# An mLSTM cell in two 128-token chunks, with unrolled steps and a new order inside a step

**Profiler page.** One profiled execution on the slowest core, in us unless ns is written; L12 is line 12 of the kernel. 1 busy time (PEld: TensorE's weight loads), 2 busy tenths in 40 slices (PEclk: granted clock), 3 DMA queues, 4 the chain that ended last, 5 costly groups with the idle time before them and its releaser, 6 DMA issues.

```text
span 514.2 us, 9842 instructions
## 1 busy us (share of the span) xinstructions
PE 422.2 (82%) x3400; PEld 328.1 (64%) x3400; DVE 337.3 (66%) x761; ACT 253.3 (49%) x588; POOL 121.1 (24%) x181
## 2 busy tenths in 40 slices
PE   1881358479699799989998998999899989858667
PEld 1550246357587688677777876787788677647555
DVE  3756778864546686777787778786885745632455
ACT  1237897438366755575485558555742422221010
POOL 7320076550020420132041204110430222040010
PEclk9996555555558577968896899698778968977789
DMA  6732100204422803370363217133702441270200
GB/s 202 261 99 49 33 0 3 39 1 107 39 44 84 82 11 59 86 79 23 55 106 49 42 59 107 20 64 88 76 23 43 100 46 24 84 83 4 42 20 21
DMA packets 141263, 31.60 MB, mean 61 GB/s; under 512 B 123414, under 2 KB 139034, under 8 KB 141227
## 3 DMA queue, kind: packets, MB, share of 16 engines
q1 hardware_dynamic: 138682, 28.92, 31.6%
q10 hardware_dynamic: 2544, 2.23, 1.3%
HBM read 20.28 MB, written 10.72 MB: 60 GB/s over the span
## 4 chain that ended last, share of the span: by engine, by line
PE 58%; DMA 10%; ACT 10%; issue 8%; DVE 8%; SPq 3%; POOL 1%; DVEq 0%; ACTq 0%; POOLq 0%
PE w L1129 7%; PE w L1130 6%; PE w L1131 6%; PE bank_x L1129 6%; PE bank_x L1131 5%; PE bank_x L1130 5%; DMA q_grp<-q_dram 3%; DMA kv_all<-in_x 3%; SPq L473 2%; ACT k_parts L698 2%; DMA kv_dram<-kv_nat 2%; PE w L1293 2%; ACT q_parts L698 2%; PE bank_o L1267 2%; PE bank_m L1239 2%
## 5 line engine op out<-in xcount | busy, mean ns | idle before, releaser
L1114 DVE SCALAR_TENSOR_TENSOR work<-bank_x,gate,work 128x256 f32<-128x256 f32 x128 | 61.6, 481 | 32.1 <-PE bank_x L1131 29.1
L1129 PE MATMUL bank_x<-we_hi,h_hi 128*128 128x512 f32 x128 | 62.7, 490 | 0.0
L1130 PE MATMUL bank_x<-we_lo,h_hi 128*128 128x512 f32 x128 | 56.9, 445 | 0.0
L1131 PE MATMUL bank_x<-we_hi,h_lo 128*128 128x512 f32 x128 | 56.3, 440 | 0.0
L1035 DVE SCALAR_TENSOR_TENSOR cell<-bank_s,decay 128x384 f32<-128x384 f32 x64 | 35.6, 556 | 30.3 <-PE bank_s L1251 18.0
L698 ACT ACTIVATE q_parts<-qt_all 32x256 fp32r<-32x256 f32 (+1 forms) x128 | 53.0, 414 | 1.5
L698 ACT ACTIVATE k_parts<-ct_all 32x256 fp32r<-32x256 f32 (+1 forms) x128 | 52.8, 412 | 1.9
L632 POOL TENSOR_TENSOR gpw<-gmv 128x2 f32<-128x2 f32 x8 | 1.6, 196 | 176.2 <-issue 133.9
L786 ACT ACTIVATE decay<-bank_m,a_b 128x256 f32<-128x256 f32 x64 | 30.2, 472 | 24.0 <-PE bank_m L1244 23.4
L942 DVE TENSOR_TENSOR k_parts<-ct_all,k_parts 32x256 fp32r<-32x256 f32 x64 | 34.9, 545 | 4.4 <-ACT q_parts L698 2.5
L1249 PE MATMUL bank_s<-q_parts,k_parts 128*128 128x256 f32 x64 | 29.1, 455 | 9.6 <-DVE cell L1035 9.5
(11 more groups left out here) (232 smaller groups left out, 1192.9 us busy)
## 6 DMA issues: line engine op xcount, KB each, us to landing
kv_dram<-kv_nat SPq DMA_DIRECT2D x8, 512.0 KB, 2.8
kv_all<-kv_dram SPq DMA_DIRECT2D x64, 64.0 KB, 3.4
kv_all<-in_x SPq DMA_DIRECT2D x2, 1024.0 KB, 11.0
work<-in_L_ffn_We ACTq DMA_DIRECT2D x2, 1024.0 KB, 15.0
vals<-in_ctx SPq DMA_DIRECT2D x16, 128.0 KB, 3.0
work<-in_x SPq DMA_DIRECT2D x8, 256.0 KB, 2.7
q_dram<-q_nat SPq DMA_DIRECT2D x8, 256.0 KB, 2.1
q_grp<-q_dram SPq DMA_DIRECT2D x8, 256.0 KB, 5.8
```

The lines of the kernel that those rows point to most:

```text
L1114: dve.scalar_tensor_tensor(out=acc[:, j, :], in0=bank_x[k % 2][:, u * D:(u + 1) * D], scalar=gate[:, j, ex:ex + 1], in1=(base if ex == 0 e ...
L1129: pe.matmul(dst, a_hi, b_hi, start=start, stop=False, skip_group_check=True)
L1130: pe.matmul(dst, a_hi, b_lo, start=False, stop=False, skip_group_check=True)
L1131: return pe.matmul(dst, a_lo, b_hi, start=False, stop=stop, skip_group_check=True)
```

**Old kernel.**

| what | value |
| --- | --- |
| time, median of 3 runs | 517.14 us (514.78 to 518.21) |
| span of the profiled execution | 514.2 us |
| TensorE (PE) busy | 422.2 us, 82% |
| VectorE (DVE) busy | 337.3 us, 66% |
| ScalarE (ACT) busy | 253.3 us, 49% |
| GpSimd (POOL) busy | 121.1 us, 24% |
| stretch 60 to 80 us (first cell): PE, DVE, ACT busy; granted clock | 12.54, 15.65, 18.70 us; 0.50 |
| stretch 120 to 140 us: PE, DVE, ACT busy; granted clock | 14.97, 10.16, 12.74 us; 0.50 |
| stretch 253 to 299 us (a full step): PE, DVE, ACT busy; granted clock | 43.73, 35.91, 28.25 us; 0.85 |
| stretch 437 to 483 us (draining, no cell): PE, DVE, ACT busy; granted clock | 35.30, 20.15, 8.82 us; 0.85 |

**Reference program.**

```python
log_f = jax.nn.log_sigmoid(fg)
cs = jnp.cumsum(log_f, axis=1)
fg_mat = cs[:, :, None] - cs[:, None, :]
log_D = jnp.where(mask, fg_mat, -jnp.inf) + ig[:, None, :]   # mask: lower triangle, 256 x 256
max_log_D = jnp.max(log_D, axis=-1, keepdims=True)
D_mat = jnp.exp(log_D - max_log_D)
qk = jnp.einsum('hsd,htd->hst', qh, kh) / np.sqrt(DH)
C = qk * D_mat
normalizer = jnp.maximum(jnp.abs(C.sum(axis=-1, keepdims=True)), jnp.exp(-max_log_D))
h = jnp.einsum('hst,htd->hsd', C / (normalizer + EPS), vh)
...
x = x + tanh(g_xattn) * layernorm(h) * ln_scale
x = x + tanh(g_ffn) * ffn(layernorm(x))     # per-token attention over heads, then sum over e of gate_e * (h2 @ We[e])
```

**Patch.** The cell works with two chunks of 128 tokens: inside a chunk the masked products are computed as before in form, and the first chunk's effect on the second goes through a state (keys weighted with the gates, times values), one product for four heads at a time. The exponent's two rows are both added on TensorE (a_rows beside m_rows), so ScalarE's exponential takes 512 columns of four blocks at once. Queries and keys are no longer split; plain f32 products over 32 partitions replace the stacked ones. GpSimd scales and adds the state's part. All 11 steps are unrolled. The order of the pieces is new, and the splitting of expert weights, attention weights and biases is placed elsewhere.

```diff
-SLOTS = ["A_cell", "B_scores", "M0", "B_max", "X0", "A_x1", "B_shift", "M1", "X1", "B_split", "A_rms",
-         "B_values", "A_norm", "M2", "X2", "A_turn", "X3", "M3", "X4", "A_down", "B_o", "A_q", "X5",
-         "A_kv", "B_turn_o", "M4", "B_wo", "X6", "M5", "X7", "B_rms", "M6", "B_turn_h2", "M7", "B_gate",
-         "M8", "B_logits"]
+SLOTS = ["M_state", "M_exp0", "A_cell", "B_scores", "B_max", "M_qk0", "A_x1", "B_shift", "M_exp1", "X0", "B_split",
+         "A_rms", "M_qk1", "B_values", "A_norm", "X1", "M_out0", "A_turn", "X2", "M_out1", "X3", "A_down", "B_o",
+         "A_q", "X4", "A_kv", "B_turn_o", "X5", "B_wo", "X6", "X7", "B_rms", "B_turn_h2", "B_gate",
+         "B_logits"]
...
-            with eng.Fori(4, B - 1) as s:
-                run(s, True, True, True, True)
+            for s in range(B + 3):
+                run(s, s < B, 1 <= s <= B, 2 <= s <= B + 1, 3 <= s)
...
# GpSimd
+                            pool.tensor_copy(wg_b[:, :, :], wg_t[:, :, s::B]).then_inc(wg_ready, 1)
...
+                            pool.tensor_tensor(kw[:, :, :], vals[:, 0, :, 0:DH],
+                                               wg_b[:, 0, :].unsqueeze(2).to_broadcast([P, NH, DH]), ALU.mult)\
+                                .then_inc(kw_ready, 1)
                         if at(s, 0):
-                            for c in range(NC):
-                                pool.wait_ge(e_hi_ready, c + 1)
...
                             split_weights()
...
+                    if slot == "M_out1" and m:
+                        pool.wait_ge(o_evict, 2 * (s + 1))
+                        pool.tensor_tensor(off_v, off_v, wg_b[:, 1, :].unsqueeze(2).to_broadcast([P, NH, VW]), ALU.mult)\
+                            .then_inc(off_scaled, 1)
+                        pool.wait_ge(off_scaled, s + 1)
+                        pool.tensor_tensor(hm[:, 1, :, :], hm[:, 1, :, :], off_v, ALU.add).then_inc(cell_done, 1)
...
# ScalarE
-            def part_hi(b, h):
...
-                for dst, rows in ((k_parts, src), (k_parts, hi_lo), (q_parts, src), (q_parts, lo_hi)):
-                    ins = act.activation(dst[rows, h, :], (ct_all if dst is k_parts else qt_all)[src, c, cols],
-                                         ACT.Copy)
...
+            act.wait_ge(eload, 16 * NC)
+            for c in range(NC):
                 act.activation(we_hi[:, c, :], we_raw[:, c, :, :].rearrange("p e n -> p (e n)"), ACT.Copy)\
                    .then_inc(e_hi_ready, 1)
...
+                    if slot in ("M_exp0", "M_exp1") and m:
...
+                            act.activation(decay[:, hh, :], bank_pair[i][:, :], ACT.Exp, scale=-1.0).then_inc(d_ready, 1)
...
+                    if at(s, 0) and slot == "M_out1":
+                        split_weights()
...
# VectorE
-                dve.tensor_tensor(k_parts[lo_hi, h, :], ct_all[src, c, cols], f32(k_parts[src, h, :]), ALU.subtract)
-                dve.tensor_tensor(q_parts[hi_lo, h, :], qt_all[src, c, cols], f32(q_parts[src, h, :]), ALU.subtract)\
-                   .then_inc(qk_lo, 1)
...
+                            dve.scalar_tensor_tensor(out=cell[:, hh, :], in0=bank_pair[i][:, :], scalar=QSCALE,
+                                                     in1=decay[:, hh, :], op0=ALU.mult, op1=ALU.mult)\
+                               .then_inc(c_ready, 1)
...
# TensorE
+                    if slot == "M_state" and m:
...
+                            ins = pe.matmul(bank_o[:, c * HH * VW:(c + 1) * HH * VW], kw_v[:, c],
+                                            vals_v[:, 0, c].rearrange("p k e -> p (k e)"), start=True, stop=True)
...
+                    if slot in ("M_exp0", "M_exp1") and m:
...
+                                pe.matmul(bank_pair[i][:, j * NC * P:(j + 1) * NC * P], a_rows[0:SLOPE + 3, j * P:(j + 1) * P],
+                                          m_rows_v[0:SLOPE + 3, :, hh, j * P:(j + 1) * P], start=(j == 0), stop=False,
+                                          skip_group_check=True)
+                        for i in range(2):
+                            pe.matmul(bank_pair[i][:, :], ident_bf[:, :], mask4[:, :, :].rearrange("p k s -> p (k s)"),
+                                      start=False, stop=True, skip_group_check=True).then_inc(mb_ready, 1)
+                    if slot in ("M_qk0", "M_qk1") and m:
...
+                                ins = pe.matmul(bank_pair[i][:, n * P:(n + 1) * P], ct_all[rows, c, cols],
+                                                qt_all[rows, c, cols], start=(n == 0), stop=(n == NC * NJ - 1),
+                                                skip_group_check=True)
+                        ins.then_inc(s_ready, 1)
+                    if slot in ("M_out0", "M_out1") and m:
...
+                                pe.matmul(bank_o[:, (2 * n + i) * VW:(2 * n + i + 1) * VW], cell[:, hh, n * P:(n + 1) * P],
+                                          vals_v[:, j, c, hh, :], start=True, stop=True)
+                        for c in range(NC):
+                            ins = pe.matmul(bank_o[:, (8 + 2 * c) * VW:(10 + 2 * c) * VW],
+                                            qt_all[:, c, s * S + P:(s + 1) * S],
+                                            state[:, c, 2 * p:2 * p + 2, :].rearrange("p k e -> p (k e)"),
+                                            start=True, stop=True)
+                        ins.then_inc(pv_done, 1)
```

More of the change, by code:

```diff
@@ L91, in build @@
     VW = DH + 1
-    TRI = P + S
+    HH = P // DH
+    NPAIR = HH // 2
+    SLOPE = NH * 3
     GP = 32 + NH
@@ L158, in build @@
         ct_all = sb("ct_all", [P, NC, B * S])
-        a_t = sb("a_t", [P, NJ, R])
+        wg_t = sb("wg_t", [P, NJ, R])
         en_t = sb("en_t", [P, NJ, R])
         vals = sb("vals", [P, NJ, NH, VW])
[L165 to L170, removed]
+        m_rows = sb("m_rows", [32, NH, S], BF16)
+        a_rows = sb("a_rows", [32, S], BF16)
+        wg_b = sb("wg_b", [P, NJ, NH])
+        kw = sb("kw", [P, NH, DH])
+        state = sb("state", [P, NC, HH, VW])
+        decay = sb("decay", [P, HH, 512])
+        cell = sb("cell", [P, HH, 512])
         hm = sb("hm", [P, NJ, NH, VW])
+        off = sb("off", [P, NC, HH, VW])
         en_b = sb("en_b", [P, NJ, NH])
@@ L211, in flat @@
             return ap.rearrange("p a b -> p (a b)").bitcast(dt)
-        cb = [t[:, 0:NJ * D].rearrange("p (j d) -> p j d", j=NJ)
-              for t in (flat(cell[:, :, :]), flat(hm[:, :, :, :].rearrange("p j h e -> p j (h e)")))]
-        gw_raw = flat(decay[0:GP, :, :])
+        cb = [cell[:, i, :].rearrange("p (j d) -> p j d", j=NJ) for i in range(2)]
+        gw_raw = flat(decay[0:GP, :, :])[:, 0:3 * D]
         gw_kv = prob_hi[0:GP, :].bitcast(F32)
@@ L235, in build @@
         kv_grp = kv_all[:, :].rearrange("p (i t c) -> p i t c", i=NG, t=T8)
-        bias_row = kv_all[0:1, 0:6 * NB].bitcast(F32).rearrange("p (k n) -> p k n", k=3)
         x0 = NG * T8 * 4 * H - 2 * B * NJ * D
         x_all = kv_all[:, x0:].bitcast(F32).rearrange("p (b j d) -> p b j d", b=B, j=NJ)
[L239 to L245, removed]
+        rows0 = NG * T8 * 4 * H - 9 * 2 * S
+        assert rows0 >= x0
+        ig, fg, row_a, row_b, row_c, row_m, en_row, zeros, wg_row = (
+            kv_all[0:R, rows0 + 2 * k * S:rows0 + 2 * (k + 1) * S].bitcast(F32) for k in range(9))
+        neg_r = sb("neg_r", [R, 1])
+        bias_nat = sb("bias_nat", [H, 3 * H])
+        bias_tmp = sb("bias_tmp", [H, 2, 3 * H])
+        bias_part = sb("bias_part", [H, 3, 3 * H], BF16)
+        m_dram = nc.dram_tensor("m_dram", [6, R, S], BF16, kind="Internal").ap()
         q_dram = nc.dram_tensor("q_dram", [S, HD * 2 * H], F16, kind="Internal").ap()
@@ L370, in kv_part, with pair_cols @@
             return kv_nat[:, j, :, :].rearrange("p r (n l) -> p (r n) l", l=2)[:, :, part]
+        def pair_cols(hh):
+            return slice(hh * DH, (hh + 1) * DH)
+        hm_v = hm[:, :, :, :].rearrange("p j (c k) e -> p j c k e", c=NC)
+        vals_v = vals[:, :, :, :].rearrange("p j (c k) e -> p j c k e", c=NC)
+        kw_v = kw[:, :, :].rearrange("p (c k) e -> p c (k e)", c=NC)
+        m_rows_v = m_rows[:, :, :].rearrange("r (c k) s -> r c k s", c=NC)
+        off_v = off[:, :, :, :].rearrange("p c k e -> p (c k) e")
+        bank_pair = [bank_m, bank_s]
         block = es.enter_context(nc.Block())
@@ L436, in _, with run @@
                                  Wo.rearrange("(h d) n -> d h n", d=HD)[c * rows + r]).then_inc(woload, 16)
-            def run(s, m, a, b, x_on, more):
+            def run(s, m, a, b, x_on):
                 f, g, e = s - 1, s - 2, s - 3
@@ L444, in run @@
                     sp.wait_ge(bias_ready, 1)
-                    sp.dma_start(bias3[:, :], bias_part[:, :, :]).then_inc(bload, 16)
+                    for k in range(3):
+                        sp.dma_start(bias3[k:k + 1, 0:D].rearrange("a (r c) -> a r c", c=H),
+                                     bias_part[:, k, 0:H]).then_inc(bload, 16)
```

(89 more changed lines are left out.)

269 lines of the change are left out of this document (91 added, 178 removed).

**Estimate beforehand.** It took two segments of TensorE's program order, 29.6 us and a 14.4 us DRAM detour, to set a step. Full steps minus 3 us, start about minus 10, draining steps minus 2: 517 less 15, 502 us, range 480 to 524.

**Effect.** The kernel now needs 16.8% more time.

| kernel | time, median (lowest to highest) | ratio to before, 95% interval |
| --- | --- | --- |
| before | 515.96 us (513.70 to 518.21) | 1 |
| after | 605.60 us (598.24 to 612.35) | 1.168 (1.159 to 1.178) |

The profiled execution of after is the longest of its four (612.35 us; its span is 610.6 us), and the ratio leaves it out.

A forecast was written before the change was run, and what follows sets the result against it.

The forecast's parts named there:

- Five full steps change by about nothing to minus 1 us each, minus 3 us.: Full steps on TensorE: 2 us less cell work, plus 1 us in the first segment, about 1 us less delay.
- that detour leaves little to win by idle ScalarE and VectorE: Keys, values and queries through DRAM, 14.4 us, plus the 29.6 us chain make 44 us; removed splits are mostly hidden mid-run.
- Cell work on TensorE falls little, 2 us a step.: Each step's cell on TensorE: 10.8 us before; after, 4.8 us small products plus 4 us scores and exponents.
- The splits ahead of the cell and in steps 0 to 2 should return about 10 us.: Start of the run, where ScalarE is the limit (18.7 of 20 us): removed splits save about 10 us.
- Strongest other side: Tail without cell pieces: TensorE idles, clock falls towards 0.50, expert products lengthen 5 us in five steps, 527 us; slower 0.22.

**Why the prediction was wrong.**

The kernel became slower by 17% (605.6 us against 516.0, ratio 1.168 with the interval 1.159 to 1.178); 502 us were predicted.

**The main cause is the new order of the pieces inside a step, not the new cell.** With the order alone changed in the manner of the change, and the old cell, its splits and its loop kept, the kernel took 599.3 us. With the new cell and unrolled steps kept and an order as of old, it took 541.4 us:

| | old order | new order |
| --- | --- | --- |
| old cell | 516.0 us | 599.3 us |
| new cell | 541.4 us | 605.6 us |

The crossed orders follow the originals in manner, since the two cells have different pieces. The effects do not add: the order costs 83.3 us with the old cell and 64.2 us with the new one. The six steps between the first and the seventh store of keys and values to DRAM (one store a step) show it too: 283.2 us before, 363.8 after, 362.8 with the old cell in the new order, 295.8 with the new cell in an old order. Unrolling cannot be the cause of the 80 us, since the kernel with the old cell and its loop has them too.

How the order costs it. Cut a step of TensorE's program in two: the tail, from the end of the up-projection (whose keys and values then go through DRAM) to the first score product, and the second segment, from there to the end of the next up-projection. Of the 80.6 us that the six steps grew by, 31.7 lie in the tails (128.3 us instead of 96.6) and 48.9 in the second segments (235.5 instead of 186.6).

In the tails, the state now stands ahead of the scores and needs v, which SyncE loads last, behind keys, values, queries and the output store. TensorE waited 50.9 us for the keys weighted with it, 37.4 of them in the six steps. Loading v early took 36.4 us off that wait and 37.8 us off the time (567.8 us); about half of the gain in the six steps was idle time (20.6 us), the other half busy time at a clock that came back sooner.

In the second segments TensorE is busy for 230.6 of the 235.5 us, so what grew is the time of its work. The clock is at half for about 173 us of them, before for about 85. Expert products follow one another by 0.43 us at half clock and by 0.23 at full, so by an estimate the 88 us more at half clock cost 44 of the 48.9 us. The clock falls at the end of the tail in the kernel before as well, but in a full step there it is 0.50 from 322 to 329 us and 0.99 behind; the new order changed how long it stays down (near half from 388 to 424 us in a step of after). The old cell in the new order shows this almost alone: its tails are as long as before (97.1 us) and its second segments 265.7 us, about 205 of them at half clock, by the same estimate 60 of the 79.1 us; the rest goes with the 43 more products that stand in each (359 instead of 316).

The tail without cell work also lets TensorE wait longer for the norm ahead of the gate (22.1 us in all, before 5.1). That wait alone is not what the order costs: with the new cell in an old order it is 24.2 us, and the kernel is 64 us faster.

The steps of the prediction, one by one:

- *"Five full steps change by about nothing to minus 1 us each, minus 3 us."* This is the step that failed. It took the two segments as given, the tail at 14.4 us by the detour through DRAM and 29.6 us from the scores to the up-projection's end, and moved cell work between them at full clock, for plus 1 us. Measured in one step: 22.0 us up to the scores and 42.9 us behind them. Two terms were put at nothing. The clock in the second segment is the larger, by the estimate above 44 us in the six steps; what it leaves of their growth is 5 us, so the count of pieces was right. The other is the wait for v ahead of the scores, 37.4 us in tails that grew by 31.7: what the state needs was not followed to SyncE's program order.
- *"... that detour leaves little to win by idle ScalarE and VectorE."* Borne out: ScalarE lost 128 us and VectorE 88 us of busy time, and even in an old order the kernel stayed above 516 us.
- *Cell work on TensorE falls little, 2 us a step.* Borne out in direction: with the new cell in an old order TensorE is busy for 262.9 us in the six steps at a mean clock of 0.75, before for 266.3 at 0.79.
- *"The splits ahead of the cell and in steps 0 to 2 should return about 10 us."* Wrong in sign. The first store of keys and values is 13.7 us later (133.6 instead of 119.9 us). The trace of after shows the first exponential at 70.02 us instead of 60.64. The gate rows' store to DRAM ahead of it is issued at 61.68 us instead of 52.14: the first pass ends 4.1 us later, two VectorE operations beside GpSimd's split of the expert weights take 3.5 us longer, and the split of the gate rows into parts is a longer chain by some 2 us. And GpSimd, in program order, splits the attention weights until 98.3 us before it finishes the first cell at 99.7 us, where before the change the cell's outputs are already divided by their normalizer at 89.66 us. This is read from the traces; no run isolated it. The new cell in an old order has 7.1 of these us.
- *Strongest other side: idle in the tail, clock falls, 5 us in each of five steps, 527 us.* Near to what happened, but mis-sized. It counted expert products alone; the whole second segment ran near half clock, and grew by 13.3 us (29.6 to 42.9) in the step measured, by 5 to 13 us in the four full steps. The wait for v was missing. And idle time in the tail is not the whole condition: filled with products that nobody reads, the tail held the clock at 1.00, and it fell in the next segment all the same.

What stays open: why the clock stays down in a segment in which TensorE is busy. So of the 52 us that are left with v loaded early (567.8 against 516.0) it is not shown how much is the tail and how much is that fewer expert products stand at the start of the second segment. Filling the tail with products that nobody reads held the clock at 1.00 there, but it fell again with the scores, and the time was 600.2 us, the extra products' own time included; with the early v as well it was 551.4 us. And why the new cell still costs 25 us in an old order (541.4) is only partly accounted for: 7.1 us ahead of the first store, 12.6 in the six steps, and 4.3 behind, of 24.0 us between the spans. In the six steps it is idle time that grew, from 16.9 to 32.9 us, and the wait for the norm rose by 19.1 us over the whole kernel. An order that holds its tail as full as the old cell's, and v early as well, was not tried.

**What to carry to other kernels.**

Before a piece is moved to the head of a step, follow its inputs to the queue that brings them: a load that was issued last because it was needed last has to move with it. A piece that looks like work to be got out of the way may be the filler of somebody else's latency; look for what TensorE will do in the wait it leaves. And when order and algorithm change at once, run the old algorithm in the new order: one edited list showed here that the order alone costs 83 us (599.3 against 516.0). Last, a stage that is always busy can still grow: look at the clock granted in it, and price how long it stays down, not only that it falls.

**What the runs showed of the hardware.**

The granted clock did not follow TensorE's busy time. The step of the kernel after, where it falls (windows), and TensorE's work there with the idle time ahead of it:

```profile
376.00:377.00 1.00, 0.00 (x0) 0.00 (x0) 0.20 (x1) 1.00 (x3) 0.92 (x2) 1.00 1.78 75
377.00:378.00 1.00, 0.27 (x2) 0.23 (x3) 0.68 (x2) 0.22 (x1) 1.00 (x2) 0.81 2.04 59
378.00:379.00 1.00, 1.00 (x6) 0.64 (x4) 0.00 (x0) 0.00 (x0) 0.41 (x3) 0.50 1.53 103
```
```profile
375.17 0.66 PE L1330 MATMUL w<-ident,work 128*128 128x128 f32 x4 [2.43 <-ACT work L819]
377.73 0.42 PE L1107 MATMUL w<-h_hi,wg_hi 128*32 128x256 f32 x1 [1.91 <-DVE h_lo L1065]
...
384.88 1.25 PE L1215 MATMUL bank_o<-vals,kw 128*128 128x132 f32 x4 [4.41 <-POOL kw L596]
```

It fell after the two waits in the norm's chain, ahead of the longer wait for v, and then stayed at a mean of 0.57 through 24.00 of 24.00 us busy. With the tail filled it was 1.00 up to the scores and fell there, with TensorE busy 6.26 of 7 us. Where v was loaded early, steps of the same instructions took 51.0 and 59.9 us, the longer with the clock at half for longer. And of one kernel, the one with v early and the tail filled, an execution of 546.60 us had a mean clock of 0.780 and one of 584.51 us 0.724.

The Trainium skill, in "TensorE: Matmul & The Clock Gate", section "HAM oscillation — how this bites in real kernels", says that a wait for a DMA lets the clock be throttled again, so that each round starts slow. This case's trace shows a round that starts slow (0.50 at the scores), but not that wait as what began it: the clock was at 0.50 from 378 us on, and the wait for v began at 380.47 us. The same page, section "What's actually happening", has it that "activity releases the throttle"; the stretch of 24.00 busy us at 0.57 is not explained by that sentence, and the measurement stands.

Two VectorE operations beside GpSimd's took longer: each, on 64 x 256 gate rows, took 0.42 us before, and they took 1.95 us (at 49.11 us) and 2.36 us (at 53.34 us) after, where GpSimd's split of the expert weights ran as two operations, from 46.29 to 50.8 and from 50.75 to 55.4 us. Each of the two ended 0.3 us behind the end of one of these, at 51.06 and 55.70 us. In the kernel before the same split ran from 64.90 to 74.65 us, and there an operation on k's parts that takes 0.42 us took 4.62 us and ended at 74.93 us, again 0.3 us behind.
